# A block of attention between two mixture-of-experts blocks: some experts' matrices loaded in the stage before, the others through rings

## The chip, the cores and the metric

One core of one Trainium2 chip runs the whole program. The metric is the device time of one execution in microseconds; the median of three runs is given with the lowest and the highest.

## The reference, cut

```python
# x: 8 sequences of 1024 tokens, D = 256. ln is a layernorm without scale and shift.
x = x + 0.5 * ffn(ln(x))        # first expert stage
x = x + attn(ln(x))             # three MLPs of 1024 hidden units, causal products
x = x + 0.5 * ffn(ln(x))        # second expert stage

def ffn(h):                     # 64 experts, top 2, at most CAP = 256 rows per expert
    t = rmsnorm(h) * rms_w
    topk_w, topk_ids = top_k(softmax(t @ gate_w.T), 2)        # then made to sum to 1
    xb = rows of t gathered by expert                        # [64, 256, 256]
    gate, up = split(einsum('ech,ehf->ecf', xb, w13), 2)     # w13 [64, 256, 256]
    yb = einsum('eci,eih->ech', silu(gate) * up, w2)         # w2  [64, 128, 256]
    shared = (silu(t @ sw_gate) * (t @ sw_up)) @ sw_down
    return weighted sum of the two rows of yb per token + shared + h
```

## The kernel before

The kernel runs in four parts: the dispatch (normalise, route and list the rows of 16 groups of 512 tokens), the first expert stage, the attention with the router of the second block in it, and a tail that goes over into the second expert stage and the final sums. An expert stage takes one expert after the other: its 256 rows come in (by two indirect gathers in the first stage, by a plain load in the second), TensorE turns them, ScalarE and VectorE split rows and w13 into a rounded part and a rest, TensorE does twelve matmuls of 128x256 for gate and up and two of 128x256 for down, and the result is stored. The matrices w13 (256 KB) and w2 (128 KB) of each expert come through a ring of four buffers in the first stage and of eight in the second; a buffer is loaded again when the expert that used it has been split (w13) or has done its down product (w2). The first four experts' matrices of the first stage are loaded in the middle of the dispatch, and the first eight of the second during the attention. The attention's own matrices wait in home_room during the first stage and are split there, one of six after every eighth expert.

Of the kernel before, what the change touches and what calls it, by code (L numbers as in the profile page):

```python
# [21 lines left out]
P = 128  # L22
D = 256
# [119 lines left out]
class Early:  # L143


    N, GATHERED = 4, 2

    def __init__(self, nc, kit, w):
# [12 lines left out]
        self.weights_loaded = kit.sem("weights_loaded")  # L161

    def load_weights(self, sp):
        for e in range(self.N):
            sp.dma_start(self.w13[e][:, :, :], self.w["w13"][e, :, :].rearrange("(p k) f -> p k f", k=KD)).then_inc(self.weights_loaded, 16)
            sp.dma_start(self.w2[e][:, :], self.w["w2"][e, :, :]).then_inc(self.weights_loaded, 16)


def dispatch(nc, outer, tag, consts, routing, x, w, xn_d, base_d, home, early):
# [3 lines left out]
    with ExitStack() as ctx:  # L173
        kit = Kit(nc, ctx, outer, tag)
        sb, ps, sem = kit.sb, kit.ps, kit.sem

        gate, rms_w = home.gate, home.rms_w
        sw_gate, sw_up = sb("sw_gate", [P, KD, INNER]), sb("sw_up", [P, KD, INNER])
# [58 lines left out]
        def _(sp):  # L237
# [25 lines left out]
            for g in range(GROUPS):  # L263
                store_xn(g)
                if g + RX < GROUPS:
                    load_x(g + RX)
                if g >= 2:
                    store_base(g - 2)
                if g == GROUPS // 2:
                    early.load_weights(sp)  # L270
# [344 lines left out]
def experts(nc, outer, tag, consts, routing, w, xn_d, y_d, home, early):  # L615
# [4 lines left out]
    with ExitStack() as ctx:  # L620
        kit = Kit(nc, ctx, outer, tag)
        sb, ps, sem = kit.sb, kit.ps, kit.sem
        w13, w2, xg = early.w13, early.w2, early.xg
        w13_hi, w13_lo = [[sb(f"w13_{part}{s}", [P, KD, 2 * INNER], fr) for s in range(F)] for part in ("hi", "lo")]
# [21 lines left out]
        @block.sync  # L646
        def _(sp):
            def load_w13(e):
                if e >= R:
                    sp.wait_ge(w_split, e - R + 1)  # L650
                sp.dma_start(w13[e % R][:, :, :], w["w13"][e, :, :].rearrange("(p k) f -> p k f", k=KD)).then_inc(w13_loaded[e % R], 16)

            def load_w2(e):
                if e >= R:
                    sp.wait_ge(y_ready, e - R + 1)
                sp.dma_start(w2[e % R][:, :], w["w2"][e, :, :]).then_inc(w2_loaded[e % R], 16)

            def store(e):
                sp.wait_ge(y_copied, e + 1)
                out = y_d[0:SLOTS, :].rearrange("(e p c) h -> e p c h", p=P, c=CH)  # L660
                sp.dma_start(out[e, :, :, :], y[e % R][:, :, :]).then_inc(y_stored[e % R], 16)

            sp.wait_ge(zero_filled, 1)
            sp.dma_start(y_d[SLOTS:SLOTS + 1, :], zero_row[0:1, :]).then_inc(zero_stored, 16)
            load_w13(R)
            load_w13(R + 1)
            for e in range(EXPERTS):
                if e + R + 2 < EXPERTS:
                    load_w13(e + R + 2)
                if R <= e + 3 < EXPERTS:  # L670
                    load_w2(e + 3)
                store(e)
            for s in range(R):
                sp.wait_ge(y_stored[s], 16 * (EXPERTS // R))
            sp.wait_ge(zero_stored, 16)
# [14 lines left out]
        def _(act):  # L690
            def round_weights(e):
                if e < R:
                    act.wait_ge(weights_loaded, 16 * 2 * R)
                else:
                    act.wait_ge(w13_loaded[e % R], 16 * (e // R))
                if e >= F:
                    act.wait_ge(gate_up_ready, e - F + 1)
                act.activation(w13_hi[e % F][:, :, :], w13[e % R][:, :, :], ACT.Copy).then_inc(w_rounded, 1)

# [25 lines left out]
            for e in range(EXPERTS):  # L725
# [6 lines left out]
                if e + 3 < EXPERTS:  # L732
                    round_weights(e + 3)
                if home and e % 8 == 7 and e // 8 < 6:
                    home.round(act, e // 8)
            copy_y(EXPERTS - 1)
# [4 lines left out]
        def _(dve):  # L741
            def split_weights(e):
                dve.wait_ge(w_rounded, e + 1)
                if e >= F:
                    dve.wait_ge(gate_up_ready, e - F + 1)
                dve.tensor_tensor(w13_lo[e % F][:, :, :], w13[e % R][:, :, :], w13_hi[e % F][:, :, :].bitcast(fp32), ALU.subtract).then_inc(w_split, 1)

# [20 lines left out]
            for e in range(EXPERTS):  # L768
# [4 lines left out]
                if e + 3 < EXPERTS:  # L773
                    split_weights(e + 3)
                if home and e % 8 == 7 and e // 8 < 6:
                    home.subtract(dve, e // 8)

        @block.tensor
        def _(pe):
# [23 lines left out]
            def down(e):  # L803
                pe.wait_ge(hidden_ready, e + 1)
                if e < R:
                    pe.wait_ge(weights_loaded, 16 * 2 * R)
                else:
                    pe.wait_ge(w2_loaded[e % R], 16 * (e // R))
                if e >= F:
                    pe.wait_ge(y_copied, e - F + 1)  # L810
                for c in range(CH):
                    last = pe.matmul(ps_y[e % F][:, c, :], hidden[e % F][:, c * P:(c + 1) * P], w2[e % R][:, :], start=True, stop=True)
                last.then_inc(y_ready, 1)
# [13 lines left out]
class Home:  # L827


    ROOM = 2048  # L830

    def __init__(self, nc, ctx, outer, w, rms_w, rms_in):
# [34 lines left out]

    def round(self, act, n):
        act.wait_ge(self.loaded[n], 16)
        act.activation(self.part(n, 0), self.room[:, n, :], ACT.Copy).then_inc(self.rounded, 1)  # L870

    def subtract(self, dve, n):
        dve.wait_ge(self.rounded, n + 1)
        dve.tensor_tensor(self.part(n, 1), self.room[:, n, :], self.part(n, 0).bitcast(fp32), ALU.subtract).then_inc(self.split, 1)


def attention_to_end(nc, outer, tag, consts, routing, home, w, base_d, y_d, base1_d, xs_d, meta_d, y2_d, out):
# [55 lines left out]
    with ExitStack() as ctx:  # L933
# [80 lines left out]
        xg += [y_rows[2][:, s // 2, CH * (s % 2):CH * (s % 2 + 1), :] for s in range(4)]  # L1014
        y += [y_rows[3][:, s // 2, CH * (s % 2):CH * (s % 2 + 1), :] for s in range(4)]
        xf = [over(f"xf{s}", [P, GT, D]) for s in range(FF)]
        xf_t = [over(f"xf_t{s}", [P, KD, GW]) for s in range(FF)]
# [63 lines left out]
        def slots_landed(e):  # L1081
# [3 lines left out]
            return slots_loaded[s], 16 * (base_halves + e // YR + 1)  # L1085

        def scattered(sems, h):
            return sems[h % 2], 16 * 2 * GT * (h // 2 + 1)
# [12 lines left out]
        def _(sp):  # L1101
# [27 lines left out]
            def load_w13(e):  # L1129
                if e >= WR:  # L1130
                    sp.wait_ge(we_split, e - WR + 1)
                sp.dma_start(e_w13[e % WR], w["w13"][e, :, :].rearrange("(p k) f -> p k f", k=KD)).then_inc(w13_loaded[e % WR], 16)

            def load_w2(e):
                if e >= WR:
                    sp.wait_ge(y_ready, e - WR + 1)
                sp.dma_start(e_w2[e % WR], w["w2"][e, :, :]).then_inc(e_w2_loaded[e % WR], 16)

# [39 lines left out]
            sp.dma_start(sw_up[:, :, :], w["sw_up"].rearrange("(k p) n -> p k n", p=P)).then_inc(sw_loaded, 16)  # L1178
            sp.dma_start(sw_down[:, :], w["sw_down"]).then_inc(sw_loaded, 16)
            store(HALVES - 2)  # L1180
            store(HALVES - 1)
            for h in (HALVES - 2, HALVES - 1):
                sp.wait_ge(*scattered(xs_scattered, h))
# [9 lines left out]
            for e in range(YR, EXPERTS + 3):  # L1193
                if e < EXPERTS:
                    load_slots(e)
                    load_w13(e)
                if WR <= e - 3:
                    load_w2(e - 3)
                if e == YR + 1:
# [3 lines left out]
                if e == EXPERTS - 18:  # L1203
                    for s in range(XR):
                        sp.wait_ge(x_stored[s], 16 * (HALVES // XR))
                    sp.wait_ge(hid_used, item(HALVES, FC - 1) + 1)
                    load_total(FE)
# [17 lines left out]
        def _(pool):  # L1225
# [146 lines left out]
            scatter_meta(last)  # L1372
            pool.wait_ge(who_loaded, 16)
            for e in range(EXPERTS):
# [10 lines left out]
        def _(act):  # L1385
# [90 lines left out]
            def round_weights(e):  # L1476
                act.wait_ge(w13_loaded[e % WR], 16 * (e // WR + 1))
                if e >= EF:
                    act.wait_ge(gate_up_ready, e - EF + 1)
                act.activation(w13_hi[e % EF], e_w13[e % WR], ACT.Copy).then_inc(we_rounded, 1)  # L1480

# [43 lines left out]

            act.wait_ge(sw_loaded, 16 * 3)
            for wt in (sw_gate, sw_up):
# [50 lines left out]
        def _(dve):  # L1578
# [404 lines left out]
            def split_weights(e):  # L1983
                dve.wait_ge(we_rounded, e + 1)
                if e >= EF:
                    dve.wait_ge(gate_up_ready, e - EF + 1)
                dve.tensor_tensor(w13_lo[e % EF], e_w13[e % WR], w13_hi[e % EF].bitcast(fp32), ALU.subtract).then_inc(we_split, 1)

# [56 lines left out]
        def _(pe):  # L2045
# [245 lines left out]
            f_turn(1)  # L2291
            pe.wait_ge(sw_loaded, 16 * 3)
            pe.wait_ge(sw_weighed, 2 * KD)
# [28 lines left out]
            def expert_down(e):  # L2322
                pe.wait_ge(hidden_ready, e + 1)
                pe.wait_ge(e_w2_loaded[e % WR], 16 * (e // WR + 1))
                if e >= EF:
# [3 lines left out]
                for c in range(CH):  # L2329
                    last = pe.matmul(ps_y[e % EF][:, c, :], e_hidden[e % EF][:, c * P:(c + 1) * P], e_w2[e % WR], start=True, stop=True)  # L2330
                last.then_inc(y_ready, 1)
# [123 lines left out]
```

## Time and profile before

| | us |
|---|---|
| median of 3 runs | 2131.63 |
| lowest, highest | 2127.39, 2133.00 |
| profiled execution, its own time | 2137.33 |
| profiled execution, its span | 2135.6 |

The span goes from the first to the last recorded work of one execution, and all stretches below are counted from its start. Over the span TensorE's matmuls are busy for 93%, VectorE for 61%, ScalarE for 50%, GpSimd for 51%. In 40 equal slices the page shows the DMA engines' busy share in tenths; the first expert stage lies in slices 4 to 7 (about 195 to 400 us), the second in slices 34 to 37 (about 1812 to 2010 us).

```profile
PEclk9997999899999999999999999999999987999999
DMA  8534898790112022032032011010100304889686
```

### The profile page before, as it was taken

Reading aid. Unit: us, or ns where it says so; the run is one execution under the profiler, and the core shown is the slowest. Engines: PE = TensorE matmul, PEld = TensorE weight load, DVE = VectorE, ACT = ScalarE, POOL = GpSimd, SP = SyncE. Lnnn points to the kernel's source line nnn. Section 1 sums busy time; section 2 is a strip of 40 time slices with the busy share of each in tenths; the row PEclk is TensorE's granted clock in tenths of the full one; section 3 lists DMA queues with packets and bytes.
Section 4 is the critical chain, followed back from the end, with each engine's and each line's share of the span. In section 5 each row is a group of like instructions: output and inputs, shape, how many; then the busy total and the mean of one; then the engine's idle time right before and its main releaser. Section 6 shows DMA issues by size and latency. Waiting matters only on the chain.

```text
span 2135.6 us, 32634 instructions
## 1 busy us (share of the span) xinstructions
PE 1980.1 (93%) x11134; PEld 1682.6 (79%) x11134; DVE 1306.2 (61%) x3507; ACT 1068.4 (50%) x1957; POOL 1079.6 (51%) x1236
## 2 busy tenths in 40 slices
PE   6996999699999999999999999999999975988987
PEld 4775888578888888888888888888888864888854
DVE  5995666546657557566566576576575453555468
ACT  6763666434445445445445454455454333555653
POOL 5654776442364564554555545645625316565500
PEclk9997999899999999999999999999999987999999
DMA  8534898790112022032032011010100304889686
GB/s 280 191 141 135 287 293 287 232 286 21 35 65 86 24 90 79 21 99 80 20 99 80 21 60 34 27 52 26 42 13 18 116 11 92 270 282 309 211 304 240
DMA packets 236407, 270.09 MB, mean 126 GB/s; under 512 B 25489, under 2 KB 186322, under 8 KB 236242
## 3 DMA queue, kind: packets, MB, share of 16 engines
q1 hardware_dynamic: 207570, 200.79, 29.4%
q0 software_dynamic: 28672, 67.22, 9.5%
q8 instruction: 89, 1.46, 0.3%
q14 instruction: 76, 0.62, 0.1%
HBM read 150.35 MB, written 117.57 MB: 125 GB/s over the span
## 4 chain that ended last, share of the span: by engine, by line
PE 66%; DVE 6%; ACT 3%; issue 3%; another core or an unknown queue 2%; POOL 1%; DMA 0%; ACTq 0%; DVEq 0%; POOLq 0%
PE attention_ring L2066 22%; PE attention_acc L2096 14%; PE attention_acc L2086 8%; PE attention_acc L2330 3%; DVE attention_hid_l L1759 2%; PE attention_work L2159 2%; PE attention_ring L2318 2%; PE attention_work L2175 2%; PE attention_work L2179 2%; PE attention_work L2142 2%; PE attention_ring L2275 2%; PE attention_acc L2318 2%; PE attention_ring L2305 2%; PE attention_work L2054 1%
## 5 line engine op out<-in xcount | busy, mean ns | idle before, releaser
L1759 DVE TENSOR_TENSOR attention_hid_l<-attention_gelu,attention_hid_h 128x512 fp32r<-128x512 f32 x384 | 284.4, 741 | 466.0 <-ACT attention_gelu L1402 296.5
L1399 ACT ACTIVATE attention_hid_h<-attention_ring,home_b 128x512 fp32r<-128x512 f32 x384 | 264.2, 688 | 549.6 <-PE attention_ring L2066 443.8
L1402 ACT ACTIVATE attention_gelu<-attention_ring,home_b 128x512 f32<-128x512 f32 x384 | 261.7, 681 | 0.0
L2066 PE MATMUL attention_ring<-attention_n_t_h,home_w_h 128*128 128x512 f32 x512 | 204.0, 398 | 1.6 <-DVE attention_n_t_l L1751 1.6
L2096 PE MATMUL attention_acc<-attention_hid_h,home_w_h 128*128 128x512 f32 x512 | 202.0, 394 | 3.2 <-DVE home_room L1776 1.7
L2066 PE MATMUL attention_ring<-attention_n_t_h,home_w_l 128*128 128x512 f32 x512 | 199.9, 390 | 0.0
L2096 PE MATMUL attention_acc<-attention_hid_l,home_w_h 128*128 128x512 f32 x512 | 199.6, 390 | 0.0
L2066 PE MATMUL attention_ring<-attention_n_t_l,home_w_h 128*128 128x512 f32 x512 | 199.6, 390 | 0.0
L2096 PE MATMUL attention_acc<-attention_hid_h,home_w_l 128*128 128x512 f32 x512 | 199.3, 389 | 0.0
L1235 POOL DMA_INDIRECT home_room<-expert_rows,routing_slots x128 | 137.2, 1072 | 91.5 <-issue 53.4
L1289 POOL DMA_INDIRECT slot_rows<-attention_xn,attention_slot_at x120 | 123.2, 1027 | 94.7 <-DVE attention_meta_at L1694 62.8
L684 POOL DMA_INDIRECT early_xg<-xn_rows,routing_affine x124 | 136.7, 1103 | 62.5 <-issue 33.5
L1300 POOL DMA_INDIRECT slot_ids<-attention_row_id,attention_meta_at x128 | 126.8, 990 | 36.7 <-issue 35.7
L2086 PE MATMUL attention_acc<-home_w_h,attention_hid_h 128*128 128x256 f32 x512 | 145.3, 284 | 0.0
L2086 PE MATMUL attention_acc<-home_w_h,attention_hid_l 128*128 128x256 f32 x512 | 144.9, 283 | 0.0
L2086 PE MATMUL attention_acc<-home_w_l,attention_hid_h 128*128 128x256 f32 x512 | 144.6, 282 | 0.0
L2096 PEld LDWEIGHTS attention_acc<-attention_hid_h,home_w_h 128*128 128x128 f32 x512 | 96.0, 188 | 31.4 <-DVE home_room L1776 9.5
L2066 PE MATMUL attention_ring<-attention_m_t_h,home_w_h 128*128 128x512 f32 x256 | 112.5, 439 | 1.4 <-DVE attention_m_t_l L1751 1.4
L2066 PEld LDWEIGHTS attention_ring<-attention_n_t_l,home_w_h 128*128 128x128 f32 x512 | 96.1, 188 | 20.7
L2096 PEld LDWEIGHTS attention_acc<-attention_hid_l,home_w_h 128*128 128x128 f32 x512 | 96.1, 188 | 20.5
L2066 PEld LDWEIGHTS attention_ring<-attention_n_t_h,home_w_h 128*128 128x128 f32 x512 | 96.4, 188 | 19.1 <-DVE attention_n_t_l L1751 1.8
L2096 PEld LDWEIGHTS attention_acc<-attention_hid_h,home_w_l 128*128 128x128 f32 x512 | 96.1, 188 | 19.2
(322 smaller groups left out, 5254.3 us busy)
## 6 DMA issues: line engine op xcount, KB each, us to landing
early_w<-in_L_ffn_w SPq DMA_DIRECT2D x64, 256.0 KB, 3.6
expert_rows<-experts_y SPq DMA_DIRECT2D x64, 256.0 KB
slot_rows<-const_zeros SPq DMA_DIRECT2D x16, 1024.0 KB
token_rows<-const_zeros SPq DMA_DIRECT2D x16, 1024.0 KB
home_room<-in_L_ffn_w SPq DMA_DIRECT2D x64, 256.0 KB
final_y_rows<-token_rows SPq DMA_DIRECT2D x32, 512.0 KB, 6.0
dispatch_x_in<-in_L_attn_x SPq DMA_DIRECT2D x16, 512.0 KB, 6.7
xn_rows<-dispatch_xn SPq DMA_DIRECT2D x16, 512.0 KB, 4.3
```

The costliest lines, as they stand in the source:

```text
L684: pool.indirect_dma_start(out=xg[e % R][:, c, :], out_offset=None, in_=xn_d, in_offset=bass.IndirectOffsetOnAxis(ap=routing["lists"][:, e, ...
L1235: pool.indirect_dma_start(out=ye[:, t, k, :], out_offset=None, in_=y_d, in_offset=bass.IndirectOffsetOnAxis(ap=routing["slots"][:, j * GT ...
L1289: pool.indirect_dma_start(out=xs_d, out_offset=bass.IndirectOffsetOnAxis(ap=slot_at[h % 2][:, k, t:t + 1], axis=0), in_=xn_of(h)[:, t, :], ...
L1300: pool.indirect_dma_start(out=meta_d, out_offset=bass.IndirectOffsetOnAxis(ap=meta_at[h % 2][:, k, t:t + 1], axis=0), in_=row_id[h % 2][:, ...
L1399: act.activation(hid[n % PARTS][0][:, :], ring[n % RING][:, :], ACT.Gelu, bias=b1[:, m, c:c + 1])
L1402: act.activation(gelu[n % GELUS][:, :], ring[n % RING][:, :], ACT.Gelu, bias=b1[:, m, c:c + 1]).then_inc(ring_free, 1)
L1759: dve.tensor_tensor(hid[n % PARTS][1][:, :], gelu[n % GELUS][:, :], hid[n % PARTS][0][:, :].bitcast(fp32), ALU.subtract).then_inc(hid_read ...
L2066: last = pe.matmul(ring[n % RING][:, :], w1[m][wp][:, k, c * P:(c + 1) * P], rows_t[xp][:, k, :], start=(q == 0), stop=(q == 2 * len(TERMS ...
L2086: last = pe.matmul(acc[e % 3][:, (t % 2) * D:(t % 2 + 1) * D], hid[s][xp][:, t * P:(t + 1) * P], w2[m][wp][:, c, :], start=(c == 0 and q = ...
L2096: last = pe.matmul(acc[e % 3][:, :], w2[m][wp][:, c, k * P:(k + 1) * P], hid[s][xp][:, :], start=(c == 0 and q == 0), stop=(c == FC - 1 an ...
L2318: last = pe.matmul(ps_gu[e % EF][:, half, :], wt[e % EF][:, k, half * INNER:(half + 1) * INNER], xt[e % EX][:, k, :], start=(n == 0), stop ...
L2330: last = pe.matmul(ps_y[e % EF][:, c, :], e_hidden[e % EF][:, c * P:(c + 1) * P], e_w2[e % WR], start=True, stop=True)
```

## The change

In the first stage, the matrices of experts 5, 10, ... 45 get buffers of their own, in memory that the attention's split matrices take later, and are loaded during groups 3 to 11 of the dispatch; the first four experts' follow in group 12. The other 55 experts take the ring of four in turn. Because the buffers lie where parts of the attention's matrices go, those are split in another order and after experts 7, 15, 23, 31, 51 and 56. In the second stage the matrices of experts 9, 13, ... 45 lie in memory of the final sums; five are loaded with the shared matrices, five after the last use of the hidden tiles, both in the tail, ahead of the slot rows. The other 54 experts take the ring of eight.

```diff
+    AHEAD = tuple(range(5, 50, 5))
...
+        users = list(range(self.N)) + [e for e in range(self.N, EXPERTS) if e not in self.AHEAD]
+        self.room_of = {e: n % self.N for n, e in enumerate(users)}
+        self.lap_of = {e: n // self.N for n, e in enumerate(users)}
+        self.next_in_room = dict(zip(users, users[self.N:]))
+        at = -(-nc.sbuf_base // 32) * 32
+        self.ahead_w13 = [nc.alloc_sbuf_tensor_at(f"ahead_w13{s}", [P, KD, 2 * INNER], fp32, offset=at + 2048 * s) for s in range(len(self.AHEAD))]
+        at += 2048 * len(self.AHEAD)
+        self.ahead_w2 = [nc.alloc_sbuf_tensor_at(f"ahead_w2{s}", [P, D], fp32, offset=at + 1024 * s) for s in range(len(self.AHEAD))]
+
+    def w13_of(self, e):
+        return self.ahead_w13[self.AHEAD.index(e)] if e in self.AHEAD else self.w13[self.room_of[e]]
+
+    def w2_of(self, e):
+        return self.ahead_w2[self.AHEAD.index(e)] if e in self.AHEAD else self.w2[self.room_of[e]]
+
+    def in_dispatch(self, e):
+        return e < self.N or e in self.AHEAD
+
+    def load_ahead(self, sp, s):
+        e = self.AHEAD[s]
+        sp.dma_start(self.ahead_w13[s][:, :, :], self.w["w13"][e, :, :].rearrange("(p k) f -> p k f", k=KD)).then_inc(self.weights_loaded, 16)
+        sp.dma_start(self.ahead_w2[s][:, :], self.w["w2"][e, :, :]).then_inc(self.weights_loaded, 16)
+
...
+        sb("ahead", [P, len(early.AHEAD) * 768 + 8])
...
-                if g == GROUPS // 2:
+                if 3 <= g < 3 + len(early.AHEAD):
+                    early.load_ahead(sp, g - 3)
+                if g == 3 + len(early.AHEAD):
                     early.load_weights(sp)
...
-            def load_w13(e):
-                if e >= R:
-                    sp.wait_ge(w_split, e - R + 1)
-                sp.dma_start(w13[e % R][:, :, :], w["w13"][e, :, :].rearrange("(p k) f -> p k f", k=KD)).then_inc(w13_loaded[e % R], 16)
-
-            def load_w2(e):
-                if e >= R:
-                    sp.wait_ge(y_ready, e - R + 1)
-                sp.dma_start(w2[e % R][:, :], w["w2"][e, :, :]).then_inc(w2_loaded[e % R], 16)
+            def load_w13_after(e):
+                if e in early.next_in_room:
+                    new = early.next_in_room[e]
+                    sp.wait_ge(w_split, e + 1)
+                    sp.dma_start(early.w13_of(new)[:, :, :], w["w13"][new, :, :].rearrange("(p k) f -> p k f", k=KD)).then_inc(w13_loaded[early.room_of[new]], 16)
+
+            def load_w2_after(e):
+                if e in early.next_in_room:
+                    new = early.next_in_room[e]
+                    sp.wait_ge(y_ready, e + 1)
+                    sp.dma_start(early.w2_of(new)[:, :], w["w2"][new, :, :]).then_inc(w2_loaded[early.room_of[new]], 16)
 
...
-            load_w13(R)
-            load_w13(R + 1)
+            load_w13_after(0)
+            load_w13_after(1)
             for e in range(EXPERTS):
-                if e + R + 2 < EXPERTS:
-                    load_w13(e + R + 2)
-                if R <= e + 3 < EXPERTS:
-                    load_w2(e + 3)
+                load_w13_after(e + 2)
+                load_w2_after(e - 1)
...
-                if e < R:
-                    act.wait_ge(weights_loaded, 16 * 2 * R)
+                if early.in_dispatch(e):
+                    act.wait_ge(weights_loaded, 16 * 2 * (R + len(early.AHEAD)))
                 else:
-                    act.wait_ge(w13_loaded[e % R], 16 * (e // R))
+                    act.wait_ge(w13_loaded[early.room_of[e]], 16 * early.lap_of[e])
...
+    ORDER, AFTER = (4, 5, 1, 3, 2, 0), (7, 15, 23, 31, 51, 56)
...
-                if home and e % 8 == 7 and e // 8 < 6:
-                    home.round(act, e // 8)
+                if e in home.AFTER:
+                    home.round(act, home.AFTER.index(e))
...
+        AHEAD = tuple(range(9, 49, 4))
+        a_flat = [tile[:, :, :].rearrange("p t d -> p (t d)") for tile in total[2:6]]
+        a_flat += [half[:, :, :, :].rearrange("p k t d -> p (k t d)")[:, lo:lo + 1024] for half in y_rows[0:2] for lo in (0, 1024)]
+        a_w13 = [a_flat[4 * (s // 5) + (s % 5) // 2][:, 512 * (s % 2 if s % 5 < 4 else 0):512 * (s % 2 if s % 5 < 4 else 0) + 512].rearrange("p (k f) -> p k f", k=KD) for s in range(10)]
+        a_w2 = [a_flat[4 * (s // 5) + 2 + (s % 5 + 2) // 4][:, D * ((s % 5 + 2) % 4):D * ((s % 5 + 2) % 4) + D] for s in range(10)]
+        users = list(range(WR)) + [e for e in range(WR, EXPERTS) if e not in AHEAD]
+        room_of, lap_of = {e: n % WR for n, e in enumerate(users)}, {e: n // WR for n, e in enumerate(users)}
+        next_in_room = dict(zip(users, users[WR:]))
...
+        def w13_landed(e):
+            if e in AHEAD:
+                return (sw_loaded, 16 * (3 + 10)) if e in AHEAD[0:5] else (who_loaded, 16 * (1 + 10))
+            return w13_loaded[room_of[e]], 16 * (lap_of[e] + 1)
+
+        def w2_landed(e):
+            return w13_landed(e) if e in AHEAD else (e_w2_loaded[room_of[e]], 16 * (lap_of[e] + 1))
...
+            def load_w13_after(e):
+                if e in next_in_room:
+                    sp.wait_ge(we_split, e + 1)
+                    load_w13(next_in_room[e])
+
+            def load_w2_after(e):
+                if e in next_in_room:
+                    sp.wait_ge(y_ready, e + 1)
+                    load_w2(next_in_room[e])
+
+            def load_ahead(experts, done):
+                for e in experts:
+                    sp.dma_start(w13_of(e), w["w13"][e, :, :].rearrange("(p k) f -> p k f", k=KD)).then_inc(done, 16)
+                    sp.dma_start(w2_of(e), w["w2"][e, :, :]).then_inc(done, 16)
...
+            load_ahead(AHEAD[0:5], sw_loaded)
             store(HALVES - 2)
             store(HALVES - 1)
+            sp.wait_ge(hid_used, item(HALVES, FC - 1) + 1)
+            load_ahead(AHEAD[5:10], who_loaded)
...
                 if e < EXPERTS:
                     load_slots(e)
-                    load_w13(e)
+                load_w13_after(e - WR)
                 if WR <= e - 3:
-                    load_w2(e - 3)
+                    load_w2_after(e - 3 - WR)
...
-                    sp.wait_ge(hid_used, item(HALVES, FC - 1) + 1)
+                    sp.wait_ge(we_split, AHEAD[4] + 1)
+                    sp.wait_ge(y_ready, AHEAD[4] + 1)
...
-            pool.wait_ge(who_loaded, 16)
+            pool.wait_ge(who_loaded, 16 * (1 + 10))
```

## Rows read from the trace of the kernel before

**Rows 1.** Busy us (instructions) per engine, granted clock, DMA share, GB/s: both expert stages.

```profile
275.00:295.00 20.00, 18.65 (x132) 17.56 (x132) 13.18 (x20) 13.30 (x27) 14.98 (x14) 1.00 0.90 289
...
375.00:395.00 20.00, 19.62 (x137) 18.11 (x135) 11.14 (x20) 13.37 (x28) 3.67 (x4) 1.00 0.66 227
...
1920.00:1940.00 20.00, 16.55 (x118) 15.43 (x116) 8.81 (x15) 9.56 (x20) 13.22 (x13) 1.00 0.90 299
```

**Rows 2.** The chain of waits, one expert of the second stage: start us, us, what.

```profile
1906.50 0.87 PE attention_acc L2330 x4
1907.37 0.46 PE attention_ring L2305 x4
1907.83 1.44 PE attention_acc L2318 x12
```

**Rows 3.** The same table by stretch: the middle of the dispatch, and the tail.

```profile
80.00:100.00 20.00, 19.99 (x133) 14.13 (x132) 19.53 (x84) 15.80 (x37) 12.74 (x19) 1.00 0.49 159
```

```profile
1700.00:1760.00 60.00, 44.38 (x253) 39.16 (x254) 28.02 (x96) 21.80 (x38) 11.11 (x14) 0.83 0.03 9
```

More of the change, by code:

```diff
@@ L622, in experts @@
         sb, ps, sem = kit.sb, kit.ps, kit.sem
-        w13, w2, xg = early.w13, early.w2, early.xg
+        xg = early.xg
         w13_hi, w13_lo = [[sb(f"w13_{part}{s}", [P, KD, 2 * INNER], fr) for s in range(F)] for part in ("hi", "lo")]
@@ L691, in round_weights @@
             def round_weights(e):
-                if e < R:
-                    act.wait_ge(weights_loaded, 16 * 2 * R)
+                if early.in_dispatch(e):
+                    act.wait_ge(weights_loaded, 16 * 2 * (R + len(early.AHEAD)))
                 else:
-                    act.wait_ge(w13_loaded[e % R], 16 * (e // R))
+                    act.wait_ge(w13_loaded[early.room_of[e]], 16 * early.lap_of[e])
                 if e >= F:
                     act.wait_ge(gate_up_ready, e - F + 1)
-                act.activation(w13_hi[e % F][:, :, :], w13[e % R][:, :, :], ACT.Copy).then_inc(w_rounded, 1)
+                act.activation(w13_hi[e % F][:, :, :], early.w13_of(e)[:, :, :], ACT.Copy).then_inc(w_rounded, 1)
             def round_rows(e):
@@ L745, in split_weights @@
                     dve.wait_ge(gate_up_ready, e - F + 1)
-                dve.tensor_tensor(w13_lo[e % F][:, :, :], w13[e % R][:, :, :], w13_hi[e % F][:, :, :].bitcast(fp32), ALU.subtract).then_inc(w_split, 1)
+                dve.tensor_tensor(w13_lo[e % F][:, :, :], early.w13_of(e)[:, :, :], w13_hi[e % F][:, :, :].bitcast(fp32), ALU.subtract).then_inc(w_split, 1)
             def split_rows(e):
@@ L774, in _ @@
                     split_weights(e + 3)
-                if home and e % 8 == 7 and e // 8 < 6:
-                    home.subtract(dve, e // 8)
+                if e in home.AFTER:
+                    home.subtract(dve, home.AFTER.index(e))
         @block.tensor
@@ L804, in down @@
                 pe.wait_ge(hidden_ready, e + 1)
-                if e < R:
-                    pe.wait_ge(weights_loaded, 16 * 2 * R)
+                if early.in_dispatch(e):
+                    pe.wait_ge(weights_loaded, 16 * 2 * (R + len(early.AHEAD)))
                 else:
-                    pe.wait_ge(w2_loaded[e % R], 16 * (e // R))
+                    pe.wait_ge(w2_loaded[early.room_of[e]], 16 * early.lap_of[e])
                 if e >= F:
@@ L811, in down @@
                 for c in range(CH):
-                    last = pe.matmul(ps_y[e % F][:, c, :], hidden[e % F][:, c * P:(c + 1) * P], w2[e % R][:, :], start=True, stop=True)
+                    last = pe.matmul(ps_y[e % F][:, c, :], hidden[e % F][:, c * P:(c + 1) * P], early.w2_of(e)[:, :], start=True, stop=True)
                 last.then_inc(y_ready, 1)
@@ L866, in part, with round, subtract @@
         return (self.w1, self.w2)[n % 2][n // 2][p][:, :, :].rearrange("p a b -> p (a b)")
-    def round(self, act, n):
+    def round(self, act, i):
+        n = self.ORDER[i]
         act.wait_ge(self.loaded[n], 16)
         act.activation(self.part(n, 0), self.room[:, n, :], ACT.Copy).then_inc(self.rounded, 1)
-    def subtract(self, dve, n):
-        dve.wait_ge(self.rounded, n + 1)
+    def subtract(self, dve, i):
+        n = self.ORDER[i]
+        dve.wait_ge(self.rounded, i + 1)
         dve.tensor_tensor(self.part(n, 1), self.room[:, n, :], self.part(n, 0).bitcast(fp32), ALU.subtract).then_inc(self.split, 1)
@@ L1015, in attention_to_end, with w13_of, w2_of @@
         y += [y_rows[3][:, s // 2, CH * (s % 2):CH * (s % 2 + 1), :] for s in range(4)]
+        AHEAD = tuple(range(9, 49, 4))
[6 more added lines that the diff above has]
+        next_in_room = dict(zip(users, users[WR:]))
+        def w13_of(e):
+            return a_w13[AHEAD.index(e)] if e in AHEAD else e_w13[room_of[e]]
+        def w2_of(e):
+            return a_w2[AHEAD.index(e)] if e in AHEAD else e_w2[room_of[e]]
         xf = [over(f"xf{s}", [P, GT, D]) for s in range(FF)]
@@ L1129, in load_w13 @@
             def load_w13(e):
-                if e >= WR:
-                    sp.wait_ge(we_split, e - WR + 1)
-                sp.dma_start(e_w13[e % WR], w["w13"][e, :, :].rearrange("(p k) f -> p k f", k=KD)).then_inc(w13_loaded[e % WR], 16)
+                sp.dma_start(w13_of(e), w["w13"][e, :, :].rearrange("(p k) f -> p k f", k=KD)).then_inc(w13_loaded[room_of[e]], 16)
             def load_w2(e):
-                if e >= WR:
-                    sp.wait_ge(y_ready, e - WR + 1)
-                sp.dma_start(e_w2[e % WR], w["w2"][e, :, :]).then_inc(e_w2_loaded[e % WR], 16)
+                sp.dma_start(w2_of(e), w["w2"][e, :, :]).then_inc(e_w2_loaded[room_of[e]], 16)
+            def load_w13_after(e):
[10 more added lines that the diff above has]
+                    sp.dma_start(w2_of(e), w["w2"][e, :, :]).then_inc(done, 16)
             def load_slots(e):
@@ L1476, in round_weights @@
             def round_weights(e):
-                act.wait_ge(w13_loaded[e % WR], 16 * (e // WR + 1))
+                act.wait_ge(*w13_landed(e))
                 if e >= EF:
                     act.wait_ge(gate_up_ready, e - EF + 1)
-                act.activation(w13_hi[e % EF], e_w13[e % WR], ACT.Copy).then_inc(we_rounded, 1)
+                act.activation(w13_hi[e % EF], w13_of(e), ACT.Copy).then_inc(we_rounded, 1)
             def round_rows(e):
@@ L1524, in f_silu_of @@
                 act.activation(f_silu[slot(g)][:, :], f_gate[slot(g)][:, :], ACT.Silu).then_inc(f_silu_ready, 1)
-            act.wait_ge(sw_loaded, 16 * 3)
+            act.wait_ge(sw_loaded, 16 * (3 + 10))
             for wt in (sw_gate, sw_up):
@@ L1986, in split_weights @@
                     dve.wait_ge(gate_up_ready, e - EF + 1)
-                dve.tensor_tensor(w13_lo[e % EF], e_w13[e % WR], w13_hi[e % EF].bitcast(fp32), ALU.subtract).then_inc(we_split, 1)
+                dve.tensor_tensor(w13_lo[e % EF], w13_of(e), w13_hi[e % EF].bitcast(fp32), ALU.subtract).then_inc(we_split, 1)
             def split_rows(e):
@@ L2291, in _ @@
             f_turn(1)
-            pe.wait_ge(sw_loaded, 16 * 3)
+            pe.wait_ge(sw_loaded, 16 * (3 + 10))
             pe.wait_ge(sw_weighed, 2 * KD)
@@ L2323, in expert_down @@
                 pe.wait_ge(hidden_ready, e + 1)
-                pe.wait_ge(e_w2_loaded[e % WR], 16 * (e // WR + 1))
+                pe.wait_ge(*w2_landed(e))
                 if e >= EF:
@@ L2329, in expert_down @@
                 for c in range(CH):
-                    last = pe.matmul(ps_y[e % EF][:, c, :], e_hidden[e % EF][:, c * P:(c + 1) * P], e_w2[e % WR], start=True, stop=True)
+                    last = pe.matmul(ps_y[e % EF][:, c, :], e_hidden[e % EF][:, c * P:(c + 1) * P], w2_of(e), start=True, stop=True)
                 last.then_inc(y_ready, 1)
```

## The prediction

> Where the change acts, both expert stages pull 896 KB per expert through the DMA engines: rows in 256 KB, w13 256 KB, w2 128 KB, result out 256 KB. Those engines are 0.90 busy at 289 to 299 GB/s [rows 1], and 896 KB at 290 GB/s is 3.1 us. The chain of waits shows TensorE needing 1.44 + 0.87 + 0.46 = 2.77 us per expert when fed [rows 2], 177 us for 64. Transfers, not TensorE, therefore set the pace; when the gathers have ended and the DMA share falls to 0.66, TensorE is busy for 19.6 of 20 us instead of 16.6 to 18.7 [rows 1].
>
> The change takes 9 x 384 KB = 3.46 MB out of the first expert stage, 11.9 us at 290 GB/s, and 10 x 384 KB = 3.93 MB out of the second, 13.5 us. Evenly spaced experts let the rings run further ahead, so the saving is spread. TensorE's floor, the two-step chains between engines and the waits that remain should keep about a third of it: I take 8 us from each stage, 16 us together. The moved bytes go to the dispatch, where TensorE and VectorE are nearly full but the DMA share is only 0.49, and to the tail, where it is 0.03 [rows 3]; I charge 1 us for both, because a few late row loads may collide in the dispatch. Sum: 2131.6 - 16 + 1 = 2116.6 us.
>
> The strongest way to the other side: the expert period is held by latencies between gather, split and matmul, not by bytes, so nothing is won, while the early loads delay the dispatch by their full 3.46 MB at 290 GB/s, which gives 2131.6 + 12 = about 2143 us.
>
> Predicted 2116.5 us, range 2107 to 2128; chances: faster 0.79, same 0.14, slower 0.07.

## The result and the profile after

The change makes the kernel slower by about a third of a per cent.

| | before | after |
|---|---|---|
| median of 11 runs, us | 2131.63 | 2137.91 |
| lowest, highest | 2127.39, 2134.90 | 2135.51, 2143.70 |
| ratio, 95% interval | | 1.0036 [1.0025, 1.0047] |
| profiled execution, its own time | 2137.33 | 2137.59 |

The two profiled executions are equal within 0.3 us, because the one of the kernel before, 2137.33 us, lies above all of its 11 timed runs. So the 6 us of the medians can't be read off their totals. The traces show where the pace did or did not change; the sizes come from the timed runs.

The same stretches after the change, against [rows 1] and [rows 3] (busy us and instructions of PE, PEld, DVE, ACT, POOL, granted clock, DMA share, GB/s):

```profile
80.00:100.00 20.00, 20.00 (x134) 14.49 (x133) 19.53 (x89) 16.22 (x37) 11.98 (x19) 1.00 0.62 199
...
275.00:295.00 20.00, 18.74 (x136) 17.75 (x135) 12.99 (x20) 12.48 (x27) 15.26 (x13) 1.00 0.81 257
...
375.00:395.00 20.00, 17.80 (x125) 16.71 (x124) 11.29 (x19) 13.01 (x25) 1.90 (x2) 1.00 0.59 199
...
1700.00:1760.00 60.00, 45.07 (x257) 39.59 (x258) 25.68 (x82) 21.34 (x36) 12.10 (x14) 0.83 0.03 9
...
1920.00:1940.00 20.00, 19.34 (x139) 18.29 (x137) 10.96 (x19) 11.81 (x26) 12.17 (x13) 1.00 0.82 268
```

The bytes moved as planned. The dispatch takes them up (DMA share 0.62 instead of 0.49, TensorE still full), and in the expert stages the share falls from 0.90 to about 0.82. The stages did not become shorter. From the first to the last result copy of ScalarE (the timeline's start times) the first stage took 193.8 us before and 196.5 us after, the second 211.4 and 212.2 us. A single trace does not fix the 2.7 us of the first stage: another kernel below with the first stage of after took 190.6 us there, and two more with that of before took 191.8 and 192.1 us. One expert of the second stage, in the chain of waits after the change, costs TensorE what it did in [rows 2]:

```profile
1916.95 0.87 PE attention_acc L2398 x4
1917.82 0.47 PE attention_ring L2373 x4
1918.28 1.44 PE attention_ring L2386 x12
```

### The profile page after: what moved, and what is told of

It reads as the page before. It is cut to its first block, busy times and chain, and to the rows that moved or that the text cites. A ratio compares the mean times of both kernels' runs of the same rounds, so it can differ in the third digit from the quotient of the medians.

```text
span 2135.9 us, 32635 instructions
## 1 busy us (share of the span) xinstructions
PE 1978.0 (93%) x11134; PEld 1681.8 (79%) x11134; DVE 1306.4 (61%) x3507; ACT 1069.8 (50%) x1957; POOL 1081.0 (51%) x1236
## 4 chain that ended last, share of the span: by engine, by line
PE 66%; DVE 6%; issue 4%; ACT 3%; another core or an unknown queue 1%; POOL 1%; DMA 0%; SPq 0%; ACTq 0%; DVEq 0%; POOLq 0%
PE attention_ring L2134 21%; PE attention_acc L2164 14%; PE attention_acc L2154 8%; PE attention_acc L2398 3%; PE attention_ring L2386 2%; DVE attention_hid_l L1827 2%; PE attention_work L2243 2%; PE attention_work L2247 2%; PE attention_work L2227 2%; PE attention_work L2210 2%; PE attention_acc L2386 2%; PE attention_ring L2373 2%; PE attention_ring L2343 2%; PE attention_work L2122 1%; PE attention_work L2184 1%
## 5 line engine op out<-in xcount | busy, mean ns | idle before, releaser
L1303 POOL DMA_INDIRECT home_room<-expert_rows,routing_slots x128 | 139.4, 1089 | 95.9 <-DVE home_room L1658 38.2
L1368 POOL DMA_INDIRECT slot_ids<-attention_row_id,attention_meta_at x128 | 127.7, 997 | 36.7 <-issue 36.5
```

What stands on the lines that cost most here:

```text
L1303: pool.indirect_dma_start(out=ye[:, t, k, :], out_offset=None, in_=y_d, in_offset=bass.IndirectOffsetOnAxis(ap=routing["slots"][:, j * GT ...
L1368: pool.indirect_dma_start(out=meta_d, out_offset=bass.IndirectOffsetOnAxis(ap=meta_at[h % 2][:, k, t:t + 1], axis=0), in_=row_id[h % 2][:, ...
```

## The experiments

The kernel before was run again beside each group of experiments (1 to 4, 5 to 7, 8 and 9), on another chip each time, and its median differs: 2129.5, 2118.0 and 2116.8 us. So each experiment is given as a ratio to the kernel before of its own group.

**1. No weight loads at all after the first experts.**

```diff
-            load_w13(R)
-            load_w13(R + 1)
             for e in range(EXPERTS):
-                if e + R + 2 < EXPERTS:
-                    load_w13(e + R + 2)
-                if R <= e + 3 < EXPERTS:
-                    load_w2(e + 3)
                 store(e)
...
                     load_slots(e)
-                    load_w13(e)
-                if WR <= e - 3:
-                    load_w2(e - 3)
```

> The kernel before, without the loads of w13 and w2 beyond the first four experts of the first stage and the first eight of the second: later experts compute with the matrices that lie in the rings. This leaves out 60 x 384 KB = 23.6 MB of the first expert stage and 56 x 384 KB = 22.0 MB of the second, about 43% of what the stages move. If transfers set the pace of the stages (the prediction's first step), both stages fall to TensorE's 2.76 us an expert: about 18 us less in the first and 20 or more in the second, so 2095 us or less. The rival: the pace is held by TensorE's own work and by its completions that reach ScalarE late (the two traces have a silu or a rounding of rows that starts 0.8 to 5 us after the end of the matmuls it waits for, some 30 us in the first stage and 60 to 70 us in the second), whatever the DMA engines do: then the time stays within 6 us of the kernel before, and the DMA share in the stages falls from 0.90 to about 0.5.

Measured: 2128.9 against 2129.5 us, ratio 0.9991 [0.9978, 1.0005]. The stretch from 200 to 375 us, before and here:

```profile
200.00:375.00 175.00, 158.76 (x1076) 148.94 (x1076) 107.24 (x169) 114.35 (x225) 120.95 (x109) 0.96 0.88 283
```

```profile
200.00:375.00 175.00, 159.61 (x1096) 150.52 (x1095) 109.02 (x171) 115.18 (x226) 120.94 (x110) 0.97 0.54 166
```

The DMA share falls from 0.88 to 0.54, and TensorE is as busy as before. The interval leaves room for 5 us at most, from more than six times the bytes that the change takes out of the stages. Transfers of weights do not set the pace.

**2 and 3. Each half of the change alone.** The first is the change's edits to the dispatch, the first expert stage and the order and places of the splits; the second its edits to the tail and the second expert stage.

> The kernel before with the first-stage half of the change alone: nine experts' matrices loaded in the dispatch, and the attention's matrices split in the other order, after experts 7, 15, 23, 31, 51 and 56. Theory A: this half costs the time, since the trace after loses 4.3 us between experts 48 and 57, where the last two splits now lie, and gets back 2.8 us where they lay before: 2133 to 2138 us. Theory B: the tail half costs it: this one is then within 2 us of the kernel before, 2130 to 2134 us. If bytes set the pace, it is 2120 to 2126 us.

> The kernel before with the second-stage half alone: ten experts' matrices loaded in the tail ahead of the slot rows, the others through the ring of eight. Theory A (the first-stage half costs the time): within 2 us of the kernel before, 2130 to 2134 us. Theory B (the tail half costs it, since ten more loads stand ahead of the slot rows and share the DMA engines with the last scatters): 2135 to 2139 us. If bytes set the pace, it is 2118 to 2126 us.

Measured: the first half 1.0019 [1.0008, 1.0030], the second half 1.0026 [1.0017, 1.0035], both over 2129.5 us. Neither theory holds alone: each half costs something, and the sum, 0.45%, agrees with the whole change's 0.36% within the intervals.

**4. Only the order and the places of the six splits.**

```diff
-                if home and e % 8 == 7 and e // 8 < 6:
-                    home.round(act, e // 8)
+                if e in home.AFTER:
+                    home.round(act, home.AFTER.index(e))
...
+    ORDER, AFTER = (4, 5, 1, 3, 2, 0), (7, 15, 23, 31, 51, 56)
```

> The kernel before with nothing of the loads changed; only the attention's matrices are split in the other order and after experts 7, 15, 23, 31, 51 and 56. If the late splits are what costs the time in the first stage, this gives as much as the first-stage half of the change, 2 to 5 us more than the kernel before. If the early loads or the new ring cost it, this one stays within 1.5 us of the kernel before.

Measured: 1.0021 [1.0008, 1.0034], as much as the whole first half. The early loads and the new ring of four add nothing that can be seen.

**5. A third less of gate and up.**

```diff
-                terms = ((w13_hi, x_hi), (w13_lo, x_hi), (w13_hi, x_lo))
+                terms = ((w13_hi, x_hi), (w13_lo, x_hi))
```

> The kernel before, with the third of the three terms of gate and up (rounded w13 times the rest of the rows) left out in both expert stages: 8 matmuls of 128x256 instead of 12 an expert, nothing else changed. In the chain twelve of them take 1.44 us, so four less are 0.48 us an expert, 61 us over 128 experts. If TensorE's own work and its late completions hold the pace of the expert stages, 40 to 61 us go: 2068 to 2090 us. If instead GpSimd's gathers and scatters hold it (two an expert at about 1.0 to 1.1 us and 0.3 us between them, 2.6 to 2.8 us), the period can't fall far under the 3.1 us of now, and 20 us or less go.

Measured: 2110.5 against 2118.0 us, ratio 0.9968 [0.9953, 0.9983]: about 7 us of the 61. From first to last result copy the first stage took 188.7 us. Busy TensorE time in the same stretch falls to 141.29 us, with hardly more experts passing (111 gathers of rows, two an expert, instead of 109):

```profile
200.00:375.00 175.00, 141.29 (x884) 129.25 (x885) 109.78 (x174) 115.33 (x231) 120.93 (x111) 0.94 0.90 291
```

**6. The tail half with all ten loads in the second place.**

```diff
-            load_ahead(AHEAD[0:5], sw_loaded)
             store(HALVES - 2)
             store(HALVES - 1)
             sp.wait_ge(hid_used, item(HALVES, FC - 1) + 1)
-            load_ahead(AHEAD[5:10], who_loaded)
+            load_ahead(AHEAD, who_loaded)
```

> The second-stage half of the change alone, with all ten experts' matrices loaded in the second place (after the last stores of the base rows, about 1777 us) and none with the shared matrices (about 1685 to 1692 us, in the last half of the attention). With five loads there the half costs 0.26%. If the collision of those five with the attention's last half costs it (in the traces the stretch from the last matmul of the main part to the last up product is 61 to 62 us with them and 55 to 59 us without), this one is within 0.1% of the kernel before, about 2130 us. If the other ring, the loads in the tail or the mere rearrangement of the stage cost it, it stays 0.2 to 0.3% slower, 2134 to 2136 us.

Measured: 1.0024 [1.0012, 1.0036], so nothing won. The trace shows one cost gone and another in its place. First the stretch 1690 to 1700 us, before, in the tail half alone, and here:

```profile
1690.00:1700.00 10.00, 8.64 (x53) 7.49 (x51) 2.47 (x3) 2.53 (x4) 7.99 (x12) 1.00 0.10 32
```

```profile
1690.00:1700.00 10.00, 4.81 (x23) 3.99 (x22) 1.39 (x2) 2.28 (x4) 8.00 (x12) 0.79 0.48 176
```

```profile
1690.00:1700.00 10.00, 10.00 (x53) 8.78 (x52) 1.52 (x3) 2.25 (x4) 5.95 (x6) 1.00 0.03 2
```

These windows lie at fixed times, and the kernels do not reach them at the same point of their work: the trace of experiment 7, on this chip and with the tail of before, has 10.00 us there too. Landmarks in the work compare better. The table has, by the start times in the timelines, the us from the issue of the shared gate matrix's load to the first of the last 16 scatters of slot rows, and from there to the issue of the first slot rows' load (the rows that the second stage starts with). The numbers in brackets are those of the experiments.

| kernel | gate matrix to scatter | scatter to slot rows |
|---|---|---|
| before | 76.6 | 38.2 |
| no weight loads (1) | 74.9 | 36.7 |
| first half (2) | 72.3 | 38.2 |
| order and places of splits (4) | 71.3 | 36.7 |
| two terms (5) | 71.3 | 35.3 |
| order alone (7) | 71.3 | 36.7 |
| tail half (3) | 79.1 | 38.3 |
| the whole change | 78.0 | 38.3 |
| tail half, all ten loads late (6) | 71.2 | 42.1 |

With five loads in the attention's last half the first stretch takes 78.0 and 79.1 us; without them, or with them moved, 71.2 to 76.6 us. The second stretch is long only where all ten loads lie in it. The chain of waits at the start of the second stage, in the run of experiment 7, which has the tail of before, and here (start us, us, what):

```profile
1763.82 22.43 issue
1786.31 4.98 DMA home_room<-slot_rows
```

```profile
1776.91 13.73 issue
1791.06 10.66 DMA home_room<-slot_rows
```

The first slot rows are asked for 5 us later and take 10.66 us to land instead of 4.98 us. GpSimd had done the last scatter of slot rows at 1784.8 us there and at 1783.9 us here. The load waits for these scatters to land; from that point it came 1.5 us later there and 6.8 us later here. From 1788 to 1790 us the DMA share was 0.06, so the ten loads no longer filled the DMA engines when the slot rows were asked for, and why these took longer to land is not shown.

**7. The new order of the splits, in the old places.**

```diff
-    ORDER, AFTER = (4, 5, 1, 3, 2, 0), (7, 15, 23, 31, 51, 56)
+    ORDER, AFTER = (4, 5, 1, 3, 2, 0), (7, 15, 23, 31, 39, 47)
```

> The kernel before with the attention's matrices split in the new order, but after experts 7, 15, 23, 31, 39 and 47 as before. All six splits have the same sizes (1.9 us on ScalarE, 2.3 us on VectorE), so that no duration, byte or position changes. If the late places of the last two splits (after 51 and 56) cost the 0.21%, this one is within 0.1% of the kernel before. If the time answers to any rearrangement of this size, it is off by 0.1 to 0.2% to either side here too.

Measured: 0.9998 [0.9987, 1.0009]. Beside experiment 4 this leaves the late places of the last two splits; the two intervals only just touch.

**8 and 9. Rows by plain transfers, then also two terms.** The base is experiment 1.

```diff
-                for c in range(CH):
-                    pool.indirect_dma_start(
-                        out=xg[e % R][:, c, :], out_offset=None, in_=xn_d, ...
+            def load_rows(e):
+                if e >= R:
+                    sp.wait_ge(turned, e - R + 1)
+                for c in range(CH):
+                    first = (2 * e + c) % TILES * P
+                    sp.dma_start(xg[e % R][:, c, :], xn_d[first:first + P, :]).then_inc(plain_loaded[e % R], 16)
```

> The kernel without later weight loads (as in the run without weights, which was within 0.1% of the kernel before), and besides with the rows of experts 2 to 63 of the first stage loaded by two plain transfers of 128 KB from consecutive rows, issued by SyncE, instead of GpSimd's two indirect gathers. Left out: the gathering of each expert's own rows, and the later weights. GpSimd has nothing to do in the first stage. If the gathers hold the pace there (1.08 us and 0.30 us between them, twice an expert), the stage, 194 us from first to last result copy with gathers, falls to TensorE's 174 to 180 us, and the total by 14 to 20 us. If TensorE's completions that reach ScalarE late hold it whatever GpSimd does, they stay (about 30 us in sum) and the stage stays within 4 us of 191.

> The same as the run with plain rows, and the third term of gate and up left out in the first stage only, 8 matmuls instead of 12. With gathers, less work on TensorE made the first stage only 5 us shorter (189 instead of 194 us between the first and the last result copy). If the gathers were what filled the gap, TensorE's floor of 2.28 us an expert, 144 us, comes within reach: 145 to 160 us. If the late completions hold the pace, the stage stays at 180 to 190 us.

Measured: 0.9902 [0.9886, 0.9919] with plain rows (2095.2 against 2116.8 us), and 0.9783 [0.9761, 0.9805] with two terms besides (2070.4 us, from only two executions). From first to last result copy the first stage takes 190.9 us in experiment 1, 175.2 us with plain rows, 151.4 us with two terms as well. With plain rows the first result copy also comes 8 us earlier (at 193.6 instead of 201.7 us). The stretch from 200 to 375 us in both:

```profile
200.00:375.00 175.00, 165.52 (x1181) 157.64 (x1179) 115.28 (x181) 127.70 (x244) 1.89 (x2) 0.99 0.56 179
```

```profile
200.00:375.00 175.00, 148.62 (x1000) 138.01 (x999) 127.97 (x213) 124.55 (x248) 19.83 (x23) 0.96 0.66 212
```

And the waits of the first stage (engine, line, what it waited for: us in total, times, longest us; "remote" is a releaser that the profile does not show), before (200 to 380 us):

```profile
ACT experts_x_hi L704 <- PE experts_ps_t L786: 22.4, 19, 4.1
ACT experts_silu L710 <- remote: 17.8, 10, 2.6
```

and with plain rows (200 to 360 us):

```profile
ACT experts_x_hi L688 <- PE experts_ps_t L773: 23.7, 44, 1.2
ACT experts_silu L694 <- PE experts_ps_gu L786: 15.3, 45, 0.3
```

The rounding of rows waited up to 4.1 us at a time, the silu up to 2.6 us with no releaser shown; with plain rows the longest are 1.2 and 0.3 us. The rounding's total did not fall (23.7 against 22.4 us): a few long waits became many short ones. So my rival, late completions of TensorE whatever GpSimd does, falls: in the first stage they come with the gathers and go with them. Whether the gathers hold the stage by GpSimd's time or through such delays, this run does not separate.

## Why the prediction was wrong

The prediction was 2116.5 us, faster by 15 us. The measured time is 2137.9 us, slower by 6 us (ratio 1.0036 [1.0025, 1.0047]). The gain stayed away because transfers did not set the pace: without any later weight loads the kernel took the same time. The loss comes from two side effects of the move: two splits of the attention's matrices that now come late (0.21%), and loads that meet urgent work in the tail (0.26%).

**The step that failed: transfers set the pace of the expert stages.** The prediction took 3.46 and 3.93 MB out of the two stages and gave 8 us back for each. (By its own KB the second is 3.84 MB; this moves nothing.) The step was argued from a DMA share of 0.90 and from 896 KB an expert at 290 GB/s, which happened to give the 3.1 us of an expert's period. With every later weight load taken out, 43% of the bytes, the DMA share in the first stage fell from 0.88 to 0.54 and the kernel took the same time (ratio 0.9991 [0.9978, 1.0005]). The interval leaves at most 5 us for the later matrices of 116 experts in both stages, and the change moved those of 19. The term of 8 us a stage was therefore nothing that can be seen, not merely too large. The Trainium skill says in "Perfetto Trace Analysis", section "Identifying the Most-Contended Engine", that occupancy misleads for DMA, since there are 16 engines, and that HBM utilization is to be used instead. By that rule the 0.90 was no evidence, and the run without weights agrees.

**What held the first stage: loading the rows by GpSimd's two indirect gathers an expert.** This is the main cause of the missing gain there. With the rows loaded by plain transfers instead, and no later weights, the ratio went to 0.9902 [0.9886, 0.9919], where leaving out the weights alone had given 0.9991. From first to last result copy the first stage shrank from 190.9 to 175.2 us, at last near TensorE's 2.77 us an expert. Only then did less matmul work pay. A third less of gate and up gave 0.3% in both stages together while the gathers were there, and another 1.2% of the kernel before (25 us), from the first stage alone, once they were gone.

The plain rows differ from the gathers in three things at once: SyncE issues them, each moves 128 KB as one plain block, and the rows are consecutive and not picked from a list. Which of these counts was not tried. GpSimd's own times do not decide it either. In the 175 us from 200 to 375 us GpSimd issued 109 gathers in the kernel before, 111 after the change, 110 without the weight bytes and 111 with a third of the gate and up matmuls left out. At two an expert this count says that the pace stayed, and not by itself who sets it. Here are the groups of GpSimd in that stretch, in that order (busy us, mean ns of one | idle us before them):

```profile
L684 POOL DMA_INDIRECT early_xg<-xn_rows,routing_affine x109 | 121.5, 1114 | 54.9 <-issue 25.9 <-PE experts_ps_t L786 16.3 <-remote 12.7
```

```profile
L711 POOL DMA_INDIRECT early_xg<-xn_rows,routing_affine x111 | 120.6, 1086 | 57.0 <-issue 26.9 <-remote 16.9 <-PE experts_ps_t L813 13.2
```

```profile
L678 POOL DMA_INDIRECT early_xg<-xn_rows,routing_affine x110 | 120.9, 1100 | 54.1 <-issue 26.5 <-PE experts_ps_t L777 16.2 <-remote 11.4
```

```profile
L684 POOL DMA_INDIRECT early_xg<-xn_rows,routing_affine x111 | 120.9, 1089 | 53.9 <-issue 27.2 <-PE experts_ps_t L786 19.4 <-remote 7.3
```

A gather is about 1.1 us busy with 0.3 us to the next, 2.8 us for the two of an expert, close to TensorE's 2.77 us and under the period of 3.1 us. The rest, some 28 us of 175, is spent waiting until TensorE has turned the rows of a buffer in the ring of four. So it is a loop of gather, landing, turn and free buffer, and not GpSimd's busy time alone; which part of it would have to shrink was not tried.

**The row that was misread.** The prediction pointed at 375 to 395 us before the change, where the DMA share falls to 0.66 and TensorE is busy for 19.6 of 20 us, as proof that transfers held TensorE back. The first half of that row says otherwise:

```profile
375.00:385.00 10.00, 10.00 (x77) 9.71 (x76) 7.18 (x13) 7.68 (x16) 3.67 (x4) 1.00 0.94 314
```

TensorE is full while the DMA share is still 0.94. What ends in this half is the gathers (3.67 us, 4 instructions; the last starts at 378.33 us); the share falls only in the second half. The row proves no limit by itself: after the change the same half has 2 gathers, a DMA share of 0.71 and TensorE at 7.80 us.

**TensorE's 2.77 us an expert** was right as a floor, before and after. It was not reached on average: the period was 3.1 us.

**The charge of 1 us for the dispatch and the tail.** The dispatch took the loads for nothing that can be seen, as forecast: changing only the order and places of the attention's six splits cost 0.21% [0.08, 0.34], and the whole first half of the change, loads included, 0.19% [0.08, 0.30]. What I passed over were the splits themselves, a side effect of where the early matrices lie. The new order in the old places cost nothing (0.9998 [0.9987, 1.0009]; the interval for new order and new places, [1.0008, 1.0034], only just touches this one). What is left is that the last two splits, 1.9 us on ScalarE and 2.3 us on VectorE each, come after experts 51 and 56 instead of 39 and 47. From the 49th to the last result copy the first stage took 39.5 to 40.2 us in five kernels with the old places, and 41.7, 42.0 and 45.1 us in three with the new. The first 48 experts took 148.6 to 151.4 us there and 151.3 to 153.6 us with the old places, so single traces show a longer end of the stage, but not the net size.

**The tail** was the larger miss: the second half of the change alone cost 0.26% [0.17, 0.35], 5.5 us. I had read a DMA share of 0.03 from the stretch 1700 to 1760 us. The first five loads go out just ahead of it, from 1686.9 to 1692.1 us after the change. From 1690 to 1700 us the DMA share is 0.10 before and 0.81 after:

```profile
1690.00:1700.00 10.00, 5.63 (x39) 4.98 (x37) 1.30 (x2) 1.76 (x3) 7.97 (x12) 1.00 0.81 299
```

A landmark in the work shows the size. From the issue of the shared gate matrix's load, just ahead of the five, to the first of the last 16 scatters of slot rows, the two traces with the five loads took 78.0 and 79.1 us, the six with no such loads 71.3 to 76.6 us (73.0 us on average), and the one with the loads moved away 71.2 us. On average that is about 5.6 us more, as much as the half costs.

With all ten loads moved to 1763 to 1777 us the half still cost 0.24% [0.12, 0.36]. The attention's last half ran freely, but the time from the last scatter of slot rows to the load that waits for the scatters to land grew from 1.5 to 6.8 us, and the first slot rows of the second stage took 10.66 us to land instead of 4.98 us. In the whole change, with only five loads in that place, they took 5.55 us and nothing of this is seen. So the tail's part of the loss comes from the five loads in the attention's last half. That this is the whole 0.26% is likely by its size and was not shown by a run of its own.

**The rival with 0.07.** The prediction's other side, a period held by "latencies between gather, split and matmul, not by bytes", was right that bytes do not hold it, and near the loop that the gathers are part of. Its chance was too small, and its price of 12 us in the dispatch did not come. That its 2143 us lie nearer to the result than the forecast is luck: the loss came from two places that had no term in the sum.

**Left open.** What holds the second expert stage, where GpSimd makes two indirect scatters an expert, was not isolated. It does not answer to the weight bytes: from first to last result copy it took 206.9 us without them, and 206.5, 208.7 and 211.4 us in three kernels with all of them and the same second stage. With the first stage's gathers gone as well it took 206.4 us.

## What to carry to other kernels

A resource that is 0.9 busy beside a period that its bytes explain is a coincidence until a run takes the bytes away. A run that takes away one feeder at a time tells which one holds a stage; a count of issues that never changes only tells that the pace did not. When a stage speeds up at its end, cut that stretch finer and see which resource stops first. When loads are moved into a quiet stretch, look up the very microseconds in which they will be issued, and what waits behind them. Compare kernels from one landmark in the work to another, and not in windows at fixed times.

## What the runs showed of the hardware

An indirect gather of 128 rows of 1 KB holds GpSimd for about 1.1 us, with 0.30 us to the next, whether the DMA share is 0.54 or 0.90 (mean 1100 and 1089 ns). Exactly six gathers between 200 and 385 us before the change take more than 1.5 us, namely 2.40 to 2.84 us, and each starts within 0.8 us of the start of one of the six subtractions of the attention's matrices on VectorE (2.29 us over 128x2048 each). That the one holds up the other was not shown by a run of its own. The third of them, beside the subtraction that starts at 275.99 us:

```profile
275.44 0.94 POOL L684 DMA_INDIRECT early_xg<-xn_rows,routing_affine  x1 [0.30 <-issue]
276.69 2.40 POOL L684 DMA_INDIRECT early_xg<-xn_rows,routing_affine  x1 [0.30 <-issue]
```

In the first stage with its gathers ScalarE now and then starts 0.8 to 4 us after the recorded end of the matmuls whose result it waits for, and the profile names no releaser or a wrong one. Summed over the delays of more than 0.75 us this was about 31 us before the change and nothing once the gathers were gone. The Trainium skill states in "Perfetto Trace Analysis", section "Per-instruction lifecycle: what the profiler-reported window actually captures", that the end recorded for TensorE is an estimate from the instruction's size. Starts that lie after such an end are in keeping with that, but no trace here measures the true end. Why the results come late beside indirect transfers is not shown by any run here.
